# A graph network of four layers: scores spread by slot in bf16 parts, own rows transposed, constants moved to VectorE

### What does this kernel compute?

```python
edge_index = jnp.stack([src, dst])
x = _layernorm(x + _L0_gnn_ref(x, edge_index, L0_gnn_W, L0_gnn_b), axis=-1)       # mean of neighbours
x = _layernorm(x + _L1_gnn_ref(x, edge_attr_64, L1_gnn_W, L1_gnn_A, src, dst), axis=-1)
x = _layernorm(x + _L2_gnn_ref(x, edge_index, edge_weight, ...), axis=-1)         # two _block calls, then @ Wp.T + bp
x = _layernorm(x + _L3_gnn_ref(x, edge_index, ...), axis=-1)                      # two _gat_conv calls with elu
...
# attention by destination (_L1_gnn_ref; _gat_conv does the same for 4 heads)
logits = z_src @ a_src + z_dst @ a_dst + e_feat @ a_e
e = jax.nn.leaky_relu(logits, ALPHA)
m = jax.ops.segment_max(e, dst, num_segments=N)
ex = jnp.exp(e - m[dst])
denom = jax.ops.segment_sum(ex, dst, num_segments=N)
alpha = ex / denom[dst]
h_out = jax.ops.segment_sum(alpha[:, None] * z_src, dst, num_segments=N)
...
# one convolution of _L2_gnn_ref (_block: layer norm, this, relu, residual)
norm = dis[row] * ew * dis[col]          # edges and self-loops
h = x @ W.T
msg = h[row] * norm[:, None]
out = jax.ops.segment_sum(msg, col, num_segments=n)
return out + b
```

### What was edited?

In the score stages the scores are split in three bf16 parts whose sum is the float32 value, slots and matrices are bf16, the three partial results are added by the VectorE reduction that takes them out of PSUM, and four slot buffers take the place of two. In the second convolution ScalarE scales the node's own rows, TensorE transposes them into a bank of their own, and VectorE adds that bank to the sums. In the first convolution the scaled identities and the constants (share times c6) move from ScalarE to VectorE, and the bias b6 goes into the constants and no longer into TensorE's products.

```diff
--- before
+++ after
@@ buffers of the program @@
-        g["slotrow"] = dram("t_slotrow", [EROWS, 2 * P])
+        g["slotrow"] = dram("t_slotrow", [EROWS, 2 * P], BF16)
...
-        g["b6"] = sb("b6", [3, D], BF16)
...
-                            ("c6", [P, D]), ("c7", [P, D]), ("b7", [P, D]),
+                            ("c6", [P, D]), ("c7", [P, D]), ("b6", [P, D]), ("b7", [P, D]),
@@ edge_rows, VectorE @@
-                last_.then_inc(slotted, 1)
+                link(last_)
+                dve.tensor_copy(slotx[:], slot[:]).then_inc(slotted, 1)
@@ edge_scores @@
+    lo, wide = (0, SCORES) if gat else (3, 1)
+    PARTS, SLOTS = 3, 4
+    PERBANK = 2 if gat else NCHUNK // 2
+    NBANK = NCHUNK // PERBANK
...
-        slotb = [ph.sb(f"slotb{k}", [P, CHUNK * P]) for k in range(2)]
-        hot = [ph.sb(f"hot{k}", [P, CHUNK * P]) for k in range(2)]
+        slotb = [ph.sb(f"slotb{k}", [P, CHUNK * P], BF16) for k in range(SLOTS)]
+        hot = [ph.sb(f"hot{k}", [P, CHUNK * P], BF16) for k in range(2)]
+        parts = ph.sb("parts", [P, ETILES, PARTS, wide], BF16)
...
@@ edge_scores, SyncE @@
-                    if c >= 2:
-                        sp.wait_ge(hotted, c - 1)
-                    sp.dma_start(slotb[c % 2][:], flat[:, c * CHUNK * P:(c + 1) * CHUNK * P].to_broadcast([P, CHUNK * P])).then_inc(slotted[c % 2], 16)
+                    if c >= SLOTS:
+                        sp.wait_ge(hotted, c - SLOTS + 1)
+                    sp.dma_start(slotb[c % SLOTS][:], flat[:, c * CHUNK * P:(c + 1) * CHUNK * P].to_broadcast([P, CHUNK * P])).then_inc(slotted[c % SLOTS], 16)
@@ edge_scores, TensorE @@
-                pe.wait_ge(loaded, 16)
+                pe.wait_ge(split, 1)
...
+                    if c // PERBANK >= 4:
+                        pe.wait_ge(evicted, c // PERBANK - 3)
...
-                        last = pe.matmul(b[:, t % 64, :], hot[c % 2][:, j * P:(j + 1) * P], bytile[:, t, :], start=True, stop=True)
+                        last = pe.matmul(pspread[c // PERBANK % 4][:, t % span, :], hot[c % 2][:, j * P:(j + 1) * P],
+                                         parts[:, t, :, :].rearrange("p k c -> p (k c)"), start=True, stop=True)
...
-                            last = pe.matmul(pshare[:, t:t + 1], hot[c % 2][:, j * P:(j + 1) * P], edge[5][:, t:t + 1], start=True, stop=True)
+                            last = pe.matmul(pshare[t // EROWS][:, t % EROWS, :], hot[c % 2][:, j * P:(j + 1) * P],
+                                             parts[:, t, :, :].rearrange("p k c -> p (k c)"), start=True, stop=True)
@@ edge_scores, VectorE @@
+                def in_parts(x):
+                    rest = cols[:].rearrange("p h t -> p (h t)")[:, 0:ETILES * wide].rearrange("p (t c) -> p t c", c=wide)
+                    link(dve.tensor_copy(parts[:, :, 0, :], x))
+                    link(dve.tensor_tensor(rest, x, parts[:, :, 0, :], ALU.subtract))
+                    link(dve.tensor_copy(parts[:, :, 1, :], rest))
+                    link(dve.tensor_tensor(rest, rest, parts[:, :, 1, :], ALU.subtract))
+                    dve.tensor_copy(parts[:, :, 2, :], rest).then_inc(split, 1)
+
+                def evict(k):
+                    dve.tensor_reduce(ends_of[:, k * span:(k + 1) * span, lo:lo + wide],
+                                      pspread[k % 4].rearrange("p t (k c) -> p t c k", k=PARTS), AX.X, ALU.add).then_inc(evicted, 1)
+                dve.wait_ge(loaded, 16)
+                in_parts(bytile[:, :, lo:lo + wide])
...
-                    dve.tensor_scalar(hot[c % 2][:], slotb[c % 2][:], g["pidx"][:], None, ALU.is_equal).then_inc(hotted, 1)
+                    dve.tensor_scalar(hot[c % 2][:], slotb[c % SLOTS][:], g["pidx"][:], None, ALU.is_equal).then_inc(hotted, 1)
+                    if (out_ + 1) * PERBANK <= c - 1:
+                        evict(out_)
+                        out_ += 1
...
-                    link(dve.tensor_tensor(g["share"][:], pshare, g["dis2"][:], ALU.add))
+                    for k in range(2):
+                        last = dve.tensor_reduce(edge[0][:, k * EROWS:(k + 1) * EROWS], pshare[k], AX.X, ALU.add)
+                    link(last)
+                    link(dve.tensor_tensor(g["share"][:], edge[0][:], g["dis2"][:], ALU.add))
@@ first_gcn_phase: stores at turn 11 instead of 15 @@
@@ first_gcn_phase, TensorE @@
-                    for j in range(GT):
-                        pe.matmul(po[:, j, :], g["ones3"][:], g["b6"][:], start=True, stop=False)
-                        for c in range(2):
-                            last = pe.matmul(po[:, j, :], aT[t.slot(R)][:, c, j, :], g["w6T"][:, c, :], start=False, stop=(c == 1))
-                    last.then_inc(product_a, 1)
+                    times(pe, po, aT[t.slot(R)], g["w6T"], 0, D).then_inc(product_a, 1)
@@ first_gcn_phase, ScalarE: owns and addends are gone @@
-                        last = act.activation(own[s][:, j, :], g["ident"][:], ACT.Copy, scale=g["dis2"][:, t.tile(j)])
...
-                        last = act.activation(add[s][:, j, :], g["c6"][:], ACT.Copy, scale=g["share"][:, t.tile(j)])
@@ first_gcn_phase, VectorE @@
+                        dve.tensor_scalar(own[s][:, j, :], g["ident"][:], g["dis2"][:, t.tile(j)], None, ALU.mult)
...
+                def addends(t):
+                    s = t.slot(R)
+                    for j in range(GT):
+                        last = dve.scalar_tensor_tensor(add[s][:, j, :], g["c6"][:], g["share"][:, t.tile(j)], g["b6"][:], ALU.mult, ALU.add)
+                    steps.mark(last)
...
-                in_turn(dve, [(3, 0, carries), (5, 0, biases), (7, 0, ys), (9, 0, coefs), (0, 0, hots)], steps, links=(3, 0))
+                in_turn(dve, [(3, 0, carries), (5, 0, biases), (7, 0, ys), (9, 0, coefs), (3, 0, addends), (0, 0, hots)], steps, links=(4, 0))
@@ second_gcn_phase: stores at turns 15 and 19 instead of 19 and 23; loads of zin wait for owned, not summed @@
@@ second_gcn_phase, TensorE @@
-                            pe.matmul(pa[:, c, j, :], rows[r][:, j, cs], hot[s][:, j, :], start=True, stop=False)
-                            last = pe.matmul(pa[:, c, j, :], zin[r][:, j, cs], own[s][:, j, :], start=False, stop=True)
+                            last = pe.matmul(pa[:, c, j, :], rows[r][:, j, cs], hot[s][:, j, :], start=True, stop=True)
                     last.then_inc(summed, 1)
+
+                def transposes_z(t):
+                    need(pe, owned, t)
+                    need(pe, met, t, back=1)
+                    turn_over(pe, pz, own[t.slot(R)], ident).then_inc(turned_z, 1)
@@ second_gcn_phase, ScalarE @@
+                def owns(t):
+                    s = t.slot(R)
+                    landed(act, in_z, t, 16)
+                    need(act, turned_z, t, back=R)
+                    for j in range(GT):
+                        last = act.activation(own[s][:, j, :], zin[t.slot(RG)][:, j, :], ACT.Copy, scale=g["dis2"][:, t.tile(j)])
+                    last.then_inc(owned, 1)
@@ second_gcn_phase, VectorE @@
-                        dve.tensor_scalar(own[s][:, j, :], g["ident"][:], g["dis2"][:, t.tile(j)], None, ALU.mult)
...
                 def carries(t):
                     need(dve, turned_a, t)
+                    need(dve, turned_z, t)
                     need(dve, carry_done, t, back=1)
+                    dve.tensor_tensor(aT[t.slot(R)][:], pz[:], aT[t.slot(R)][:], ALU.add).then_inc(met, 1)
+                    yield
+                    need(dve, met, t)
                     last = yield from carried(dve, steps, g["wside"], aT[t.slot(R)], aT[t.before().slot(R)], t)
```

More of the change, by code:

```diff
@@ L178, in weights @@
         prod = ph.sb("prod", [P, 2, 4, D])
-        bias = ph.sb("bias", [1, 3, D])
-        parts = ph.sb("parts", [1, 3, 3, D], BF16)
-        rest = ph.sb("rest", [1, 3, 2, D])
+        bias = ph.sb("bias", [1, 2, D])
+        parts = ph.sb("parts", [1, 2, 3, D], BF16)
+        rest = ph.sb("rest", [1, 2, 2, D])
         pt = [ph.ps(f"pt{k}", [P, 2 * D]) for k in range(4)]
@@ L207, in _ @@
                     load(att[:, k, :], a[name].rearrange("(a h) c -> a (h c)", a=1).to_broadcast([P, D]))
-                for k, name in (("bb6", "L2_gnn_b6"), ("b7", "L2_gnn_b7"), ("gb1", "L3_gnn_b1"), ("gb2", "L3_gnn_b2"),
+                for k, name in (("b6", "L2_gnn_b6"), ("b7", "L2_gnn_b7"), ("gb1", "L3_gnn_b1"), ("gb2", "L3_gnn_b2"),
                                 ("bpw", "L2_gnn_bp")):
                     load(g[k][:, 0:D], a[name].rearrange("(a c) -> a c", a=1).to_broadcast([P, D]))
-                for k, name in enumerate(("L0_gnn_b", "L3_gnn_b2", "L2_gnn_b6")):
+                for k, name in enumerate(("L0_gnn_b", "L3_gnn_b2")):
                     load(bias[:, k, :], a[name].rearrange("(a c) -> a c", a=1))
                 sp.wait_ge(split, 1)
-                for k, name in enumerate(("b0", "b2", "b6")):
+                for k, name in enumerate(("b0", "b2")):
                     for part in range(3):
```

(63 more changed lines are left out.)

5 lines of the change are left out of this document (1 added, 4 removed).

### Where does the old version spend its time?

The page is one execution under the profiler, slowest core; times in us unless marked ns, Lnnn a source line. Parts: engine busy times, 40 slices in busy tenths (PEclk is TensorE's granted clock), DMA queues, the critical chain, the costliest instruction groups (busy, mean ns, idle before and its releaser), DMA issues. The chain is left out here.

```text
span 6556.9 us, 110833 instructions
## 1 busy us (share of the span) xinstructions
PE 4933.0 (75%) x24742; PEld 3960.3 (60%) x24742; DVE 4777.7 (73%) x16418; ACT 3220.5 (49%) x6941; POOL 3389.3 (52%) x3190
## 2 busy tenths in 40 slices
PE   2978869959998999797877899998959992003443
PEld 2514447847777888776655688888747771002343
DVE  5797768857886687597656787884568955458997
ACT  0007867746664355155666444441635535572554
POOL 0067777767774720264333322224715547774777
PEclk6559989979998899699999999996979985555555
DMA  2005679524444676286666555654746655563555
GB/s 63 1 4 182 200 145 159 179 89 139 142 135 125 206 242 226 64 249 199 198 181 176 195 197 193 200 188 135 206 130 189 185 158 167 145 183 113 184 182 156
DMA packets 695419, 1050.70 MB, mean 160 GB/s; under 512 B 233386, under 2 KB 293245, under 8 KB 695072
## 3 DMA queue, kind: packets, MB, share of 16 engines
q1 hardware_dynamic: 561760, 786.19, 38.8%
q0 software_dynamic: 133312, 261.08, 15.5%
HBM read 627.62 MB, written 420.63 MB: 160 GB/s over the span
## 5 line engine op out<-in xcount | busy, mean ns | idle before, releaser
L968 POOL DMA_INDIRECT rows<-t_p,srcpos x396 | 452.1, 1142 | 421.2 <-POOLq L140 181.3
L968 POOL DMA_INDIRECT rows<-t_z,srcpos x198 | 224.1, 1132 | 557.6 <-PE pa L2495 449.8
L1917 POOL DMA_INDIRECT got<-t_scores,srcpos x396 | 424.5, 1072 | 124.0 <-issue 123.7
L2861 PE MATMUL pg<-rows,hot 128*128 128x256 f32 x396 | 236.9, 702 | 303.1 <-DVE ag L2909 290.7
L968 POOL DMA_INDIRECT rows<-t_x,srcpos x198 | 198.2, 1001 | 484.2 <-POOLq L140 383.5
L968 POOL DMA_INDIRECT rows<-t_xz,srcpos x198 | 201.5, 1018 | 358.6 <-PE pa L2323 280.0
L1951 PE MATMUL bank<-ident,cols 128*99 128x128 f32 x36 | 6.4, 346 | 463.7 <-DVE cols L2014 463.7
L673 POOL DMA_INDIRECT nodelo<-t_holes,rankx x198 | 205.9, 1040 | 276.5 <-DMA t_holes<-holesT 216.5
L1011 DVE SCALAR_TENSOR_TENSOR aT<-aT,wside 128x2 f32<-128x2 f32 x1584 | 272.9, 214 | 57.3 <-ACT aT L1756 10.5
L1933 PE MATMUL bank<-bytile,hot 128*128 128x8 f32 x1188 | 254.4, 361 | 49.1 <-DVE hot L1988 49.1
L2861 PEld LDWEIGHTS pg<-rows,hot 128*128 128x128 f32 x396 | 103.8, 322 | 309.1 <-issue 255.1
(11 more groups left out here) (578 smaller groups left out, 17741.8 us busy)
## 6 DMA issues: line engine op xcount, KB each, us to landing
t_x<-x SPq DMA_DIRECT2D x198, 256.0 KB
t_p<-p SPq DMA_DIRECT2D x198, 256.0 KB
phi<-t_p SPq DMA_DIRECT2D x198, 256.0 KB
plo<-t_p SPq DMA_DIRECT2D x198, 256.0 KB
slotb<-t_slotrow SPq DMA_DIRECT2D x66, 576.0 KB, 4.1
t_x<-x1s SPq DMA_DIRECT2D x99, 256.0 KB
t_xz<-x1s SPq DMA_DIRECT2D x99, 256.0 KB
xs<-t_x SPq DMA_DIRECT2D x99, 256.0 KB
```

What stands on the lines that cost most here:

```text
L968: pool.indirect_dma_start(out[:, j, :], None, table, bass.IndirectOffsetOnAxis(idx[:, m * GT + j:m * GT + j + 1], 0), bounds_check=table.s ...
L1917: pool.indirect_dma_start(got[:, t, :], None, src, bass.IndirectOffsetOnAxis(g["srcpos"][:, t:t + 1], 0), bounds_check=P * NQ - 1, oob_is_ ...
L2861: pe.matmul(pg[:, j, 0:D], hot[s][:, j, :], rows[r][:, j, :], start=True, stop=True)
```

### How long did it take before?

| | value |
|---|---|
| time, median of 3 runs | 6567.19 us (6548.34 to 6568.35) |
| the profiled execution's own time, and its span | 6558.64 us, 6556.9 us |
| PE, PEld, DVE, ACT, POOL busy over the span | 75%, 60%, 73%, 49%, 52% |
| VectorE in the first convolution, 3080 to 3670 us | 358.34 us busy |
| VectorE in the second convolution, 3670 to 4485 us | 649.63 us busy |
| comparison of one chunk of slots, 128x1152 float32 (L1988) | 856 ns, x66 in three stages |
| idle VectorE before the first convolution's comparisons (L2389) | 63.7 us, 63.6 of it issue |
| scaled identities of the second convolution on VectorE (L2572) | 55.4 us, x198 of 280 ns |
| constants of the second convolution on VectorE (L2580) | 86.2 us, x198 of 476 ns |
| addition of a 128x512 bank out of PSUM on VectorE (L2593) | 68.4 us, x99 of 690 ns |
| third score stage, GpSimd: gathers and scatters | 212.2 + 209.0 us busy, 60.4 + 76.5 us idle before them, 19.4 of it for rows of ScalarE |
| third score stage, spread, 5350 to 5446 us | TensorE 84.78 us busy at clock 0.50 |

### What was expected?

It took TensorE to bound the spreads, share pass and second convolution, GpSimd the third score stage, and VectorE to become the first convolution's limit. Gains 45 + 55 + 45 + 19 + 65 + 25 = 254 us gave 6313 us (6220 to 6415).

### What happened to the run time?

Run time went down by 2.2%.

The changed kernel took 6418.28 us (median of 4 runs, 6411.51 to 6422.13), the kernel before 6562.77 us beside it (6548.34 to 6568.35): a ratio of 0.9783 (95% interval 0.977 to 0.9796), 144 us less. The profiled execution has a span of 6409.8 us.

| stage, us | before | after | difference |
|---|---|---|---|
| all up to the first score stage | 2085.8 | 2074.2 | -11.6 |
| first score stage and share pass | 660.2 | 550.2 | -110.0 |
| attention | 343.0 | 343.3 | +0.3 |
| first convolution | 590.0 | 554.4 | -35.6 |
| second convolution | 813.8 | 894.7 | +80.9 |

A forecast was written before the change was run, and what follows sets the result against it.

The forecast's parts named there:

- Score stages: Spreads and share pass, bound by TensorE's float32 products: bf16 gives about 45 us in each of two spreads, share pass 55.
- third stage: Third score stage, paced by GpSimd's 396 gathers and scatters (545 us): gets back only 19 us of scatters' waiting for rows.
- the five passes that split the scores: Score stages, ahead of the comparisons: passes that split the scores, estimated at 8 us.
- Second convolution: Second convolution, bound by TensorE: transposes replace own-row products, 94 us leave TensorE, VectorE rises to 663 us; 65 us gained.
- First convolution: First convolution: TensorE loses 55.8 us; VectorE at 499 us plus some 63 us of stalls limits near 565; 25 us gained.
- The rival of the slow side: Both convolutions: TensorE's savings don't show, VectorE's added 141 and 68 us do; score stages give 164; 6612 us (slower: 0.03).

### Why was the prediction right in direction and wrong in size?

I forecast 6313 us (6220 to 6415); the kernel took 6418.28. Main cause of the measured outcome: spreading the scores by bf16 products gave 176 us in the three score stages (110.0, 55.7 and 10.5 us), and in the second convolution a ring of waits between TensorE and VectorE made a loss of 81 us where I had counted a gain of 65. With only the order of two TensorE stages swapped, so that the sums leave that ring, the kernel took 6322.04 us and the second convolution 806.0 us instead of 894.7; with that convolution put back as it was, 6327.48 us. With the scores alone changed it took 6297.15 us: the changes to the two convolutions together cost 121 us.

- **Score stages: right.** I said that TensorE's float32 products with 128x128 weights bound the spread and that slot loads would set the pace after; 45 us a spread, 55 for the share pass, 19 in the third stage. Measured: the first stage 110 us with the share pass, the second 55.7, the third 10.5: 176 for the 164 forecast. The third gave half of what I put (GpSimd's rows there add up to 539 us and not the 545 that I wrote, which changes nothing). With the products back in float32 and bf16 slots kept, a spread took 90 us again, TensorE busy 84.79 of them; the rival, that the loads were the bound, is out. The spreads took 38, 43 and 45 us where I put 50: the bf16 products cost 9 us and not 21, since their records overlap, and in the first stage the five passes that split the scores took 2 us in all where I put 8, without a row to go by.
- **Second convolution: the step that failed.** I took 94 us off TensorE (153.9 us of own-row products against 59.4 of transposes) and counted 65 us gained; it lost 81. Two things were wrong. First, the saving was mis-sized: the records of float32 products overlap, so the united busy time of one of two interleaved groups counts most of the other. By the distance of their starts the own rows cost 0.89 us a turn and the transposes 0.46, 43 us in 99 turns. Second, I named the transposes' wait for VectorE's addition but worked out no price for it and did not follow it round: that addition stands behind four instructions that begin with a wait for TensorE's own w7 product, while the transposes stand ahead of the sums and the next w7 product. Away from the start and from the eight places where VectorE's loop starts a new round, a turn of this ring takes 8.34 us, where TensorE's unbroken work took 7.90 before, and 7.45 with the sums ahead of the transposes (by the starts 7.47). So 76 such turns lost 34 us with the ring (632.0 us for 598.1) and gain 33 without it (565.0). Of the rest of the 81 us, 29 lie in the 16 turns at the eight loop ends (171.1 us for 142.2) and 17 in the first six turns (50.7 for 33.4). At a loop end VectorE's idle time falls into the ring: a turn there, with 5.17 us of VectorE waiting for issue, took 11.99 us. With the ring gone the loop ends still took 161.5 us, where the old convolution in the changed kernel took 128.5 us; VectorE's idle time for issue was 45.4 us against 24.0. So the stage as a whole came out at 806.0 us, no better than that one's 800.3. How much of this is the place of the loop stays open.
- **First convolution: about right, for a wrong reason.** I forecast 565 us with VectorE as the limit (499 us busy), and 554.4 came (472.6 busy). But I carried 63 us of VectorE's idle time at the comparisons over as a fixed cost. It was not: the untouched code took 526.0 us when only the scores were changed, and 529.3 us in the kernel before with 11 VectorE fills put ahead of it. In the changed kernel 31 us of such idle time were left; moved by 62 fills it had 3.4 us and took 514.4 us. So the change itself is worth 12 to 15 us, and most of the 36 us seen is the luck of place. By the same luck the scores alone came out 259 us faster than before, 79 more than their own stages gave.
- **Sum.** Of the miss of 105 us the second convolution makes 146; 12 us in the score stages, 11 in the first convolution and 16 at both ends of the kernel (11.6 and 5.0 us) went the other way. The code at the ends is nearly the same, and the time up to the first score stage lay between 2073.7 and 2091.1 us over all eight kernels; the cause stays open.
- **The rival of the slow side** (VectorE's added work shows whole in both convolutions) didn't come about: in the second convolution VectorE is busy 676 us in 894 and, in another order on TensorE, the same 675 us in 806.

### What carries over to other kernels?

Before a product is traded for a transpose with an addition on another engine, follow the new wait once round: write down what stands ahead of the signalling instruction in its engine's order and what stands behind the waiting one, and add that up against the turn. Put the waiting stage behind the work that the ring needs. Cost pipelined products by the distance of their starts in the timeline, not by the united busy time of a group. And when a stage that nobody touched changes, look at "issue" idle time at the loop's end and at the packets of the instruction queue before giving the difference to the edit. A few fills ahead of the loop show it: eleven of them made the untouched kernel 74 us faster.

### What did the runs show of the hardware that was not expected?

Where a loop lies in VectorE's instruction stream can cost a tenth of its stage. The first convolution's loop, 286 instructions, took 590.0 us in one place and 529.3 us eleven instructions further, with nothing else changed; idle time for issue went from 63.6 to 3.5 us, and packets of the instruction queue from 52 to 12. The changed loop, 357 instructions, went from 554.4 to 514.4 us by a move of 62, idle time from 31.0 to 3.4 us, and with the scores' products put back to float32 the last head attention (278 instructions, not touched by that) took 47 us more, with 51.6 us of such idle time for 4.6 and again 52 packets for 12. That the packets are VectorE's instructions, fetched again on each round of the loop, is inferred: they come and go with its idle time.

The Trainium skill (Advanced Engine Details and Errata, section "ISA Cache") says that an engine other than TensorE holds 32 KB of instructions, in two lines of 16 KB or 256 instructions. The three loops above are longer than one such line; the packets of this queue were about 8 KB (0.43 MB in 52 packets), and whether a packet is a whole line no run here shows.

A stall can cost more than its length, in the work that follows. TensorE around one loop end of the second convolution, after the change, in order of time:

```profile
4062.11 3.52 PE L962 MATMUL po<-g1w,xT 128*128 128x264 f32 x8 [1.92 <-DVE p L2670]
...
4072.00 1.94 PE L962 MATMUL po<-g1w,xT 128*128 128x264 f32 x8
```

The granted clock around it (the third number from a row's end):

```profile
4058.00:4062.00 4.00, 2.18 (x13) 1.62 (x10) 0.72 (x3) 0.60 (x1) 1.08 (x2) 1.00 0.24 71
4062.00:4066.00 4.00, 3.89 (x11) 3.04 (x12) 4.00 (x12) 0.00 (x0) 0.00 (x0) 0.57 0.59 185
4066.00:4070.00 4.00, 3.53 (x25) 3.06 (x24) 4.00 (x17) 3.62 (x8) 0.94 (x1) 1.00 0.40 148
```

After 1.92 us without work the same product takes 3.52 us, near twice the 1.94 us of the next turn, and the granted clock is 0.57 there, near the lower of its two levels (1.2 GHz), for 1.00 before and after. Over the stage the granted clock is 0.97, and was 0.99 before.
